# A mixture of experts between two recurrences: items of 96 slots in column tiles, transposed by VectorE, with two items' products interleaved

## Chip, cores, metric

One core of one Trainium2 chip. The metric is the device time of one execution, in microseconds; the kernel before took 10,977.12 us (median of 3 runs, 10,973.88 to 10,981.73).

## The reference, cut to what matters

Four layers follow each other on x of shape (2, 2048, 512), all in fp32: a leaky recurrence, a mixture of experts, a gated recurrence (GRU), and an output layer with weights adapted to a condition. The change touches the second:

```python
xk = x + dxprev * time_maa_k
e_idx = token_ids * 5099 % 16                      # 16 experts, a hash of the token id
pos = position of the token within its expert      # kept while pos < C = 256
buf = zeros((E*C+1, D)).at[slot].set(xk)
h = square(relu(einsum('ecd,edf->ecf', expert_in, w_key)))      # 512 -> 1024
expert_out = einsum('ecf,efd->ecd', h, w_value)                 # 1024 -> 512
r = sigmoid(xr @ w_recept.T)
return r * expert_out[slot]
```

## The kernel before, in words

The 2048 time steps are cut into four quarters of 512 steps and two batch rows, 1024 tokens each. `cond_resid_program` runs: conditioning and routing; the leaky recurrence of the first quarter; then for each quarter m a `mixture`, and between the mixtures a block of `recurrences` that steps the leaky recurrence of quarter m and the GRU of quarter m-1 together (an outer loop, L1164, of three turns after a first one written out); at the end the GRU of the last quarter and the output. The recurrences are written out step by step and fill most of the time; all stages follow each other with a barrier of all engines between them.

`routing` (once, VectorE) gives each token a slot: within its quarter, its rank in its expert. An "item" is one expert's slots of one quarter, 128 of them; a second round of sixteen items would be run where an expert has more than 128 tokens in a quarter (`k.pairs` holds the number of pairs of items, read into registers).

`mixture` is `experts` and then `combine`. `experts` first makes the tokens' rows and scatters them into the DRAM tensor `expert_in` (block c1, L758 on), while SyncE loads the key and value weights of experts 0 and 1. Then comes the loop over pairs of items (block c2, L848 on), which the change rewrites. Each engine has its own queue of instructions, and per item they do this:

- SyncE (L874 to L881) waits until the value product of the item two before has ended, and loads `w_key` (2 MB), `w_value` (2 MB) and the item's rows (256 KB) into the buffers of that parity.
- TensorE transposes the rows (L891), multiplies with the key weights, 128 tokens stationary and 512 columns of weights moving (L898), transposes the squared hidden rows (L904), and multiplies with the value weights (L910).
- VectorE copies the transposed rows out of PSUM (L941), squares (L944), copies the transposed hidden rows (L947) and the output (L950). ScalarE applies ReLU (L923) and issues the store of the output to `expert_out` (L925).

One copy each of `xt`, the ReLU and hidden tiles serves all items, so an item's steps follow one another. `combine` gathers the rows back and adds them.

`matvec` (L119) and `project` (L127) of the recurrences already use column tiles: four matmuls with a stationary tile of at most 32 columns each, at `tile_position=(0, 32*j)`, write to four groups of 32 PSUM partitions, each with 128 moving columns. VectorE's transpose (L706 and others) turns 32x32 blocks.

Of the kernel before, what the change touches and what calls it, by code (L numbers as in the profile page):

```python
# [4 lines left out]
F32 = mybir.dt.float32  # L5
# [27 lines left out]
PASSES = CAP // P  # L33
# [221 lines left out]
def routing(nc, k, dram):  # L255

    with ExitStack() as ctx:
# [22 lines left out]
        late = sb("late", [P, NT])  # L280
        pairs = sb("pairs_f", [1, 2 * NM])
# [13 lines left out]
        def _(pool):  # L295
            pool.iota(iota_e[:], pattern=[[1, E]], base=0, channel_multiplier=0).then_inc(made, 1)
            pool.iota(iota_n[:], pattern=[[P, NT]], base=E * CAP, channel_multiplier=1).then_inc(made, 1)
# [9 lines left out]
        def _(dve):  # L307
# [49 lines left out]
            for q in range(Q):  # L357
# [6 lines left out]
            step(dve.tensor_scalar(late[:], rank[:], float(P), None, ALU.is_gt))  # L364
            step(dve.tensor_scalar(slot[:], ef[:], float(P), -1.0, ALU.mult, ALU.add))
            step(dve.tensor_tensor(slot[:], slot[:], rank[:], ALU.add))
            step(dve.tensor_scalar(dif[:], late[:], float((E - 1) * P), None, ALU.mult))
            step(dve.tensor_tensor(slot[:], slot[:], dif[:], ALU.add))
            dve.tensor_tensor(late[:], late[:], keep[:], ALU.mult).then_inc(late_made, 1)
# [6 lines left out]
            step(dve.tensor_scalar(slot[:], slot[:], -float(E * CAP), None, ALU.add))  # L376
            step(dve.tensor_tensor(slot[:], slot[:], keep[:], ALU.mult))
            step(dve.tensor_scalar(slot[:], slot[:], float(E * CAP), None, ALU.add))
# [3 lines left out]
            step(dve.tensor_reduce(pairs[:].rearrange("p (b m) -> p b m", b=B),  # L382
                                   k.banks[2][0:1, 0:NT].rearrange("p (b m q) -> p b m q", b=B, m=NM), AX_X, ALU.add))
            step(dve.tensor_tensor(pairs[:, 0:NM], pairs[:, 0:NM], pairs[:, NM:2 * NM], ALU.add))
            step(dve.tensor_scalar(pairs[:, 0:NM], pairs[:, 0:NM], 1.0, None, ALU.min))
            step(dve.tensor_scalar(pairs[:, 0:NM], pairs[:, 0:NM], float(E // 2), float(E // 2), ALU.mult, ALU.add))
            step(dve.tensor_copy(k.pairs[:], pairs[:, 0:NM]))

        @block.tensor
        def _(pe):  # L390
            pe.wait_ge(made, 7)
            pe.wait_ge(v, 7)
            flat = hot[:].rearrange("p n e -> p (n e)")
            pe.matmul(k.banks[0][:, :], upto[:], flat, start=True, stop=True)
            pe.matmul(k.banks[1][:, :], ones[:], flat, start=True, stop=True).then_inc(counted, 1)
            pe.wait_ge(late_made, 1)
            pe.matmul(k.banks[2][:, 0:NT], ones[:], late[:], start=True, stop=True).then_inc(late_counted, 1)
# [7 lines left out]
def recurrences(nc, k, dram, leaky, gru, out=None):  # L405
# [7 lines left out]
    with ExitStack() as ctx:  # L413
# [55 lines left out]
        if adapter:  # L469
            @block.sync  # L470
            def _(sp):
# [4 lines left out]
                def clear_slots(p):  # L476

                    for name in ("expert_in", "expert_out"):
                        sp.dma_start(dram[name][bass.ds(p * (2 * P), 2 * P), :].rearrange("(q p) d -> p q d", p=P),
                                     zeros[:].unsqueeze(1).to_broadcast([P, 2, D])).then_inc(zero_out, 16)  # L480
# [4 lines left out]
                sp.dma_start(dram["expert_out"][E * CAP:E * CAP + 1, :], zeros[0:1, :]).then_inc(zero_out, 16)  # L485
# [257 lines left out]
def experts(nc, k, dram, m, recept):  # L743

    tag = k.next_run()
    with ExitStack() as ctx:
# [9 lines left out]
        w_in = [sem(f"m_w_in{s}") for s in range(2)]  # L756
        maa_in, recept_in, shifted, mixed, rows_t, rows_ready, idx_ready, rows_free, xr_mixed, r_ps, r_ready = (sem("m_" + n) for n in (
            "maa_in", "recept_in", "shifted", "mixed", "rows_t", "rows_ready", "idx_ready", "rows_free", "xr_mixed", "r_ps", "r_ready"))  # L758
        with ExitStack() as c1:
# [9 lines left out]
            def _(sp):  # L769
# [3 lines left out]
                for s in range(2):  # L773
                    sp.dma_start(key[s][:], dram["w_key"][s]).then_inc(w_in[s], 16)
                    sp.dma_start(val[s][:], dram["w_value"][s]).then_inc(w_in[s], 16)
# [72 lines left out]
        with ExitStack() as c2:  # L848
            sb2 = lambda n, s: c2.enter_context(nc.sbuf_tensor(n + tag, s, F32))
            xin = [sb2(f"xin{s}", [P, D]) for s in range(2)]  # L850
            xt = sb2("xt", [P, KC, P])
            rel = [sb2(f"relu{h}", [P, 512]) for h in range(FH)]
            sq = [sb2(f"hidden_rows{h}", [P, 512]) for h in range(FH)]
            hid = sb2("hidden", [P, FC, P])
            yo = [sb2(f"yo{s}", [P, D]) for s in range(2)]
            x_in = [sem(f"m_x_in{s}") for s in range(2)]
            y_out = [sem(f"m_y_out{s}") for s in range(2)]
            x_ps, xt_ready, key_ps, rel_ready, sq_ready, hid_ps, hid_ready, val_ps, yo_ready = (
                sem("m_" + n) for n in (
                    "x_ps", "xt_ready", "key_ps", "rel_ready", "sq_ready", "hid_ps", "hid_ready", "val_ps", "yo_ready"))  # L860
            block = c2.enter_context(nc.Block())

            def pairs_of(engine):

                return engine.value_load(k.pairs[0:1, bass.ds(m, 1)], min_val=E // 2, max_val=PASSES * E // 2)

            def slots(name, item):
                return dram[name][bass.ds(item * P, P), :]

            @block.sync  # L870
            def _(sp):
                pairs = pairs_of(sp)
                for s in range(2):
                    sp.dma_start(xin[s][:], slots("expert_in", s)).then_inc(x_in[s], 16)  # L874
                with sp.Fori(0, pairs - 1) as i:
                    for s in range(2):
                        item = 2 * i + s + 2
                        sp.wait_ge(val_ps, 2 * i + s + 1)
                        sp.dma_start(key[s][:], dram["w_key"][bass.ds(item % E, 1)].rearrange("e p a b -> (e p) a b")).then_inc(w_in[s], 16)
                        sp.dma_start(val[s][:], dram["w_value"][bass.ds(item % E, 1)].rearrange("e p a b -> (e p) a b")).then_inc(w_in[s], 16)  # L880
# [359 lines left out]
```

## Time and profile before

| | us |
|---|---|
| median of 3 runs | 10,977.12 |
| profiled execution | 10,955.1 |
| its span (first to last instruction) | 10,953.3 |
| mean granted TensorE clock | 0.986 of full speed |
| TensorE busy | 10,183.5 (93%) |
| VectorE busy | 4,736.8 (43%) |
| ScalarE busy | 2,403.9 (22%) |

Times in rows are microseconds from the first instruction. PE is TensorE's matmuls, PEld its weight loads (they overlap), DVE VectorE, ACT ScalarE, POOL GpSimd, SP SyncE; a name with q is that engine's sequencer. L119 is line 119 of the kernel. In PEclk, 9 is 90% or more of full speed. An fp32 matmul counts as two instructions. A granted clock of 1.00 is 2.4 GHz and 0.50 is 1.2 GHz.

### The profile page before, as it was taken

Reading aid. Unit: us, or ns where it says so; the run is one execution under the profiler, and the core shown is the slowest. Engines: PE = TensorE matmul, PEld = TensorE weight load, DVE = VectorE, ACT = ScalarE, POOL = GpSimd, SP = SyncE. Lnnn points to the kernel's source line nnn. Section 1 sums busy time; section 2 is a strip of 40 time slices with the busy share of each in tenths; the row PEclk is TensorE's granted clock in tenths of the full one; section 3 lists DMA queues with packets and bytes.
Section 4 is the critical chain, followed back from the end, with each engine's and each line's share of the span. In section 5 each row is a group of like instructions: output and inputs, shape, how many; then the busy total and the mean of one; then the engine's idle time right before and its main releaser. Section 6 shows DMA issues by size and latency. Waiting matters only on the chain. (4 is left out here: it accounts for less than half of the span.)

```text
span 10953.3 us, 611383 instructions
## 1 busy us (share of the span) xinstructions
PE 10183.5 (93%) x285198; PEld 8180.6 (75%) x285199; DVE 4736.8 (43%) x19229; ACT 2403.9 (22%) x10971; POOL 313.0 (3%) x739
## 2 busy tenths in 40 slices
PE   6777889999999889999999889999999889999999
PEld 4444449999999559999999469999998457777776
DVE  3333225555555335555555235555555233333333
ACT  1111102222222112222222012222222011111111
POOL 0000000000000000000000000000000000000000
PEclk9999999999999999999999999999999999999999
DMA  2000350000000430000000520000000510000000
GB/s 87 33 33 25 137 198 5 5 5 5 5 5 5 178 151 5 5 5 5 5 5 5 219 109 5 5 5 5 5 5 38 234 65 6 6 6 8 6 6 13
DMA packets 67491, 453.32 MB, mean 41 GB/s; under 512 B 8833, under 2 KB 8833, under 8 KB 39778
## 3 DMA queue, kind: packets, MB, share of 16 engines
q1 hardware_dynamic: 50658, 381.17, 8.9%
q8 instruction: 2213, 36.26, 1.4%
q10 hardware_dynamic: 9216, 16.78, 0.4%
q0 software_dynamic: 5120, 16.78, 0.4%
q14 instruction: 284, 2.33, 0.1%
HBM read 364.30 MB, written 50.40 MB: 38 GB/s over the span
## 5 line engine op out<-in xcount | busy, mean ns | idle before, releaser
L119 PE MATMUL bank<-weights,h_gru 128*2 128x128 f32 x131072 | 4014.2, 274 | 116.1 <-DVE h_gru L725 115.9
L119 PEld LDWEIGHTS bank<-weights,h_gru 128*2 128x2 f32 x131072 | 3453.4, 111 | 417.5 <-DVE h_gru L725 270.2
L119 PE MATMUL bank<-weights,h_leaky 128*2 128x128 f32 (+1 forms) x65536 | 2172.2, 273 | 229.5 <-ACT h_leaky L611 229.5
L119 PE MATMUL bank<-weights,rh_run 128*2 128x128 f32 (+1 forms) x65536 | 2189.0, 274 | 34.5 <-DVE rh_run L708 13.5
L119 PEld LDWEIGHTS bank<-weights,h_leaky 128*2 128x2 f32 (+1 forms) x65536 | 1753.5, 97 | 522.7 <-ACT h_leaky L611 516.0
L119 PEld LDWEIGHTS bank<-weights,rh_run 128*2 128x2 f32 (+1 forms) x65536 | 1607.9, 97 | 586.2 <-DVE rh_run L708 579.1
L706 DVE STREAM_TRANSPOSE r_t_run<-bank 128x128 f32<-128x128 f32 x2048 | 649.2, 317 | 1166.1 <-PE bank L119 1166.1
L723 DVE STREAM_TRANSPOSE h_t_run<-bank 128x128 f32<-128x128 f32 x2048 | 649.2, 317 | 632.1 <-PE bank L119 631.2
L731 DVE STREAM_TRANSPOSE l_t_run<-bank 128x128 f32<-128x128 f32 x2048 | 648.9, 317 | 632.5 <-PE bank L119 508.2
L606 ACT ACTIVATE l_gate_and_h_run<-l_t_run 128x8 f32<-128x8 f32 x2048 | 444.4, 217 | 1793.2 <-DVE l_t_run L731 1793.2
L603 ACT ACTIVATE cand_and_keep_run<-h_t_run 128x8 f32<-128x8 f32 x2048 | 442.9, 216 | 1695.6 <-DVE h_t_run L723 1695.6
L594 ACT ACTIVATE gate_r_run<-r_t_run 128x8 f32<-128x8 f32 x2048 | 429.2, 210 | 1598.1 <-DVE r_t_run L706 1598.1
L710 DVE STREAM_TRANSPOSE z_t_run<-bank 128x128 f32<-128x128 f32 x2048 | 648.7, 317 | 225.4 <-PE bank L119 5.7
L596 ACT ACTIVATE zero_and_z_run<-z_t_run 128x8 f32<-128x8 f32 x2048 | 444.6, 217 | 1366.6 <-DVE z_t_run L710 1366.6
L733 DVE TENSOR_TENSOR_SCAN l_update_run<-l_x_ring_run,l_gate_and_h_run 128x16 f32<-128x16 f32 x2048 | 393.8, 192 | 579.2 <-ACT l_gate_and_h_run L606 579.2
L725 DVE TENSOR_TENSOR_SCAN h_gru<-zero_and_z_run,cand_and_keep_run 128x16 f32<-128x16 f32 x2048 | 393.2, 192 | 577.5 <-ACT cand_and_keep_run L603 577.5
L127 PE MATMUL bank<-weights,g_x_proj_run 128*32 128x128 f32 x12672 | 633.5, 274 | 2.2 <-ACT bank L582 2.2
L708 DVE TENSOR_TENSOR rh_run<-gate_r_run,h_gru 128x8 f32<-128x8 f32 x2048 | 361.2, 176 | 564.0 <-ACT gate_r_run L594 564.0
L718 DVE SCALAR_TENSOR_TENSOR cand_and_keep_run<-zero_and_z_run,h_gru 128x8 f32<-128x8 f32 x2048 | 356.8, 174 | 470.4 <-ACT zero_and_z_run L596 466.1
L611 ACT ACTIVATE h_leaky<-l_update_run 128x8 f32<-128x8 f32 x2048 | 436.0, 213 | 528.7 <-DVE l_update_run L733 528.7
L898 PE MATMUL bank<-weights,xt_run 128*128 128x512 f32 x1024 | 465.4, 608 | 68.8 <-DVE xt_run L941 68.8
L910 PE MATMUL bank<-weights,hidden_run 128*128 128x512 f32 x1024 | 456.6, 599 | 0.0
(159 smaller groups left out, 4128.4 us busy)
## 6 DMA issues: line engine op xcount, KB each, us to landing
weights<-in_w_key SPq DMA_DIRECT2D x64, 2048.0 KB, 8.4
weights<-in_w_value SPq DMA_DIRECT2D x64, 2048.0 KB, 13.1
ada_w_run<-in_w SPq DMA_DIRECT2D x16, 1024.0 KB
xin_run<-expert_in SPq DMA_DIRECT2D x64, 256.0 KB, 13.1
expert_out<-yo_run ACTq DMA_DIRECT2D x64, 256.0 KB, 10.3
weights<-in_wg SPq DMA_DIRECT2D x12, 1024.0 KB, 15.1
weights<-in_ug SPq DMA_DIRECT2D x12, 1024.0 KB, 22.2
acts<-in_x SPq DMA_DIRECT2D x8, 1024.0 KB, 20.2
```

The costliest lines, as they stand in the source:

```text
L119: last = pe.matmul(bank[32 * j:32 * j + m, 0:P], states[:, q, :], w[:, q, j * P:(j + 1) * P], start=False, stop=(q == KC - 1), tile_positi ...
L127: last = pe.matmul(bank[32 * j:32 * j + B * G, 0:P], x[:, q, :], w[:, q, j * P:(j + 1) * P], start=False, stop=(q == KC - 1), tile_positio ...
L596: act.activation(second(times_g[:]), turned(tz, s), ACT.Sigmoid).then_inc(z_gate, 1)
L603: act.activation(first(add_g[:]), turned(th, s), ACT.Tanh).then_inc(cand, 1)
L606: act.activation(first(add_l[:]), turned(tl, s), ACT.Sigmoid).then_inc(l_gate, 1)
L611: act.activation(at(k.h_leaky, u + 1), second(up[:]), ACT.Tanh).then_inc(l_h, 1)
L706: dve.transpose(tr[:], bank[R][p][:, 0:P]).then_inc(pre_r, 1)
L710: dve.transpose(tz[:], bank[Z][p][:, 0:P]).then_inc(pre_z, 1)
L723: dve.transpose(th[:], bank[H][p][:, 0:P]).then_inc(pre_h, 1)
L731: dve.transpose(tl[:], bank[L][p][:, 0:P]).then_inc(l_pre, 1)
L898: last = pe.matmul(k.banks[1 + h][:, :], xt[:, o, :], key[s][:, o, h * 512:(h + 1) * 512], start=(o == 0), stop=(o == KC - 1))
L910: last = pe.matmul(k.banks[5][:, :], hid[:, f, :], val[s][:, f, :], start=(f == 0), stop=(f == FC - 1))
```

## The change

Items get 96 slots, so up to three rounds of items are possible; the DRAM tensors have 3 x 16 x 96 = 4608 slots. The 96 tokens of an item are three groups g of 32. An item's rows are loaded by four DMAs, one for each 128 columns j, into 32 partitions each, so that one VectorE transpose of 32x32 blocks gives `xt` with 32 tokens of group g as a stationary tile. Both products use column tiles: 2 halves x 3 groups x 4 features x 4 tiles. The hidden rows are transposed by VectorE too; TensorE's transposes go. The weights' rows are put in the matching order on the host. Key and value weights have semaphores of their own, every tile of the block has two copies, and TensorE's order becomes: key of item n+1, value of item n, key of item n+2, value of item n+1. ScalarE copies the output out of PSUM and stores it by four DMAs.

The diff, cut to its core:

```diff
+PT = 96
+NGT = PT // 32
+PASSES = -(-CAP // PT)
+SLOTS = PASSES * E * PT
...
-            step(dve.tensor_scalar(late[:], rank[:], float(P), None, ALU.is_gt))
+            for over in range(2):
+                step(dve.tensor_scalar(late[:, over], rank[:], float((over + 1) * PT), None, ALU.is_gt))
...
+            def slots(name, item, j):
+                return dram[name][bass.ds(item * PT, PT), j * P:(j + 1) * P].rearrange("(g r) c -> r g c", r=32)
             @block.sync
+                def load_x(item, s):
+                    for j in range(NG):
+                        sp.dma_start(xin[s][32 * j:32 * j + 32], slots("expert_in", item, j)).then_inc(x_in[s], 16)
+                def next_key(before, s):
+                    sp.wait_ge(key_ps, before * FH + FH)
+                    load_key(before + 2, s)
+                    sp.wait_ge(xt_ready, before + 1)
+                    load_x(before + 2, s)
+                def next_val(before, s):
+                    sp.wait_ge(val_ps, before + 3)
+                    load_val(before + 2, s)
+                load_x(0, 0)
+                load_x(1, 1)
+                sp.wait_ge(key_ps, FH)
+                sp.dma_start(key[0][:], dram["w_key"][2]).then_inc(key_in[0], 16)
+                sp.wait_ge(xt_ready, 1)
+                load_x(2, 0)
+                with sp.Fori(0, less) as i:
+                    next_key(2 * i + 1, 1)
+                    next_val(2 * i, 0)
+                    next_key(2 * i + 2, 0)
+                    next_val(2 * i + 1, 1)
...
             @block.tensor
+                def keys(item, s, loads):
+                    pe.wait_ge(key_in[s], loads)
+                    pe.wait_ge(xt_ready, item + 1)
+                    for h in range(FH):
+                        pe.wait_ge(rel_ready, item * FH + h + 1)
+                        for g in range(NGT):
+                            for q in range(KC):
+                                for j in range(NG):
+                                    last = pe.matmul(k.banks[2 * s + h][32 * j:32 * j + 32, g * P:(g + 1) * P], xt[s][:, g, q, :],
+                                                     key[s][:, q, h * 512 + j * P:h * 512 + (j + 1) * P],
+                                                     start=(q == 0), stop=(q == KC - 1), tile_position=(0, 32 * j), skip_group_check=True)
+                        last.then_inc(key_ps, 1)
+                def values(item, s, loads):
+                    pe.wait_ge(val_in[s], loads)
+                    pe.wait_ge(hid_ready, item * FH + FH)
+                    pe.wait_ge(yo_ready, item + 1)
...
+                keys(0, 0, 16)
+                with pe.Fori(0, less + 1) as i:
+                    keys(2 * i + 1, 1, 16 * i + 16)
+                    values(2 * i, 0, 16 * i + 16)
+                    keys(2 * i + 2, 0, 16 * i + 32)
+                    values(2 * i + 1, 1, 16 * i + 16)
+                keys(less * 2 + 3, 1, less * 16 + 32)
+                values(less * 2 + 2, 0, less * 16 + 32)
+                values(less * 2 + 3, 1, less * 16 + 32)
...
             @block.scalar
+                def relu(item, s):
+                    for h in range(FH):
+                        act.wait_ge(key_ps, item * FH + h + 1)
+                        act.wait_ge(sq_made, item * FH + h + 1)
+                        act.activation(rel[s][:, h], k.banks[2 * s + h][:, 0:NGT * P], ACT.Relu).then_inc(rel_ready, 1)
+                def store(item, s, before):
+                    act.wait_ge(val_ps, item + 3)
+                    act.wait_ge(y_out[s], before)
+                    act.activation(yo[s][:].rearrange("p g c -> p (g c)"), k.banks[4 + s][:, 0:NGT * P], ACT.Copy).then_inc(yo_ready, 1)
+                    act.wait_ge(yo_ready, item + 3)
+                    for j in range(NG):
+                        act.dma_start(slots("expert_out", item, j), yo[s][32 * j:32 * j + 32]).then_inc(y_out[s], 16)
...
             @block.vector
+                def turn_x(item, s, loads):
+                    dve.wait_ge(x_in[s], loads)
+                    dve.transpose(xt[s][:].rearrange("p g q r -> p (g q r)"), xin[s][:].rearrange("p g c -> p (g c)")).then_inc(xt_ready, 1)
+                def turn_hidden(item, s):
+                    for h in range(FH):
+                        dve.wait_ge(rel_ready, item * FH + h + 1 + 2 * FH)
+                        dve.tensor_tensor(sq[s][:, h], rel[s][:, h], rel[s][:, h], ALU.mult).then_inc(sq_made, 1)
+                        dve.wait_ge(sq_made, item * FH + h + 1 + 2 * FH)
+                        if h == 0:
+                            dve.wait_ge(val_ps, item + 1)
+                        dve.transpose(hid[s][:, h].rearrange("p g q r -> p (g q r)"), sq[s][:, h]).then_inc(hid_ready, 1)
...
+                with dve.Fori(0, less + 1) as i:
                     for s in range(2):
+                        turn_hidden(2 * i + s, s)
+                        turn_x(2 * i + s + 2, s, 64 * i + 128)
```

`less` is the number of pairs less two, 6 where there are sixteen items. `val_ps` starts at 2, `sq_made` and `rel_ready` at 4.

## Rows read from the trace of the kernel before

**Rows 1.** The page: busy times, GB/s in 40 slices, instruction queue.
```profile
PE 10183.5 (93%) x285198; PEld 8180.6 (75%) x285199; DVE 4736.8 (43%) x19229; ACT 2403.9 (22%) x10971; POOL 313.0 (3%) x739
...
GB/s 87 33 33 25 137 198 5 5 5 5 5 5 5 178 151 5 5 5 5 5 5 5 219 109 5 5 5 5 5 5 38 234 65 6 6 6 8 6 6 13
...
q8 instruction: 2213, 36.26, 1.4%
```

**Rows 2.** Windows, first expert stage; last columns: granted clock, DMA share, GB/s.
```profile
1265.50:1283.40 17.90, 16.01 (x38) 7.35 (x39) 3.37 (x5) 1.19 (x2) 0.00 (x0) 0.81 0.01 4
1283.40:1550.00 266.60, 235.59 (x660) 109.81 (x659) 59.49 (x90) 17.91 (x30) 0.00 (x0) 1.00 0.63 249
```

**Rows 3.** Timeline: first item's key product, one later item, the last output.
```profile
1267.30 9.78 PE L898 MATMUL bank<-weights,xt_run 128*128 128x512 f32 x16 [0.86 <-DVE xt_run L941]
...
1287.76 7.13 PE L898 MATMUL bank<-weights,xt_run 128*128 128x512 f32 x16 [1.09 <-DVE xt_run L941]
...
1305.56 7.13 PE L898 MATMUL bank<-weights,xt_run 128*128 128x512 f32 x16 [1.09 <-DVE xt_run L941]
...
1554.27 0.34 ACTq L925 DMA_DIRECT2D expert_out<-yo_run  x1
```

**Rows 4.** SyncE's timeline: start and end of the first and last expert stage.
```profile
1262.91 0.82 SPq L874 DMA_DIRECT2D xin_run<-expert_in  x2
1559.11 0.34 SPq L73 DMA_DIRECT2D weights<-in_wz  x1
...
8512.10 0.81 SPq L874 DMA_DIRECT2D xin_run<-expert_in  x2
8807.21 0.34 SPq L73 DMA_DIRECT2D weights<-in_wz  x1
```

**Rows 5.** TensorE's timeline in the recurrences: column tiles, from one step to the next.
```profile
1595.20 1.06 PE L127 MATMUL bank<-weights,l_x_proj_run 128*32 128x128 f32 x32
1596.07 1.93 PE L119 MATMUL bank<-weights,h_gru 128*2 128x128 f32 x64
...
1599.84 0.40 PE L127 MATMUL bank<-weights,g_x_proj_run 128*32 128x128 f32 x8
1600.06 1.93 PE L119 MATMUL bank<-weights,h_gru 128*4 128x128 f32 x64
```

**Rows 6.** Groups by line: busy us, mean ns of one, then idle before.
```profile
L706 DVE STREAM_TRANSPOSE r_t_run<-bank 128x128 f32<-128x128 f32 x2048 | 649.2, 317 | 1166.1 <-PE bank L119 1166.1
...
L944 DVE TENSOR_TENSOR hidden_rows_run<-relu_run 128x512 f32<-128x512 f32 x128 | 88.6, 693 | 472.2 <-ACT relu_run L923 472.2
...
L923 ACT ACTIVATE relu_run<-bank 128x512 f32<-128x512 f32 x128 | 76.4, 597 | 1053.3 <-PE bank L898 1053.3
...
L950 DVE COPY yo_run<-bank 128x512 f32<-128x512 f32 x64 | 44.3, 692 | 413.1 <-PE bank L910 413.1
```

**Rows 7.** DMA queues: windows 1283.4:1550, 1553:1558 (one store), 37:37.5 (128-byte pieces), 1263:1283.
```profile
q1 hardware_dynamic: 6048, 62.39, 58.9%
...
expert_out<-yo_run ACTq DMA_DIRECT2D x15, 256.0 KB, 10.4
...
q10 hardware_dynamic: 144, 0.26, 13.9%
...
expert_out<-yo_run ACTq DMA_DIRECT2D x1, 256.0 KB, 2.0
...
q1 hardware_dynamic: 144, 0.02, 21.6%
...
q8 instruction: 1, 0.02, 0.4%
```

**Rows 8.** Branches at the loops' ends (min/median/max ns), and VectorE behind the outer jump.
```profile
L886 PEldq COMPARE_BRANCH  x32: 76/212/228, 1297.9 to 8794.8; - x32
...
L1164 PEldq COMPARE_BRANCH  x3: 86/3930/4175, 3998.2 to 8834.0; - x3
...
4003.96 0.07 DVE L679 MEMSET zero_and_z_run<- 128x16 f32 x1 [2.03 <-issue]
```

More of the change, by code:

```diff
@@ L755, in experts @@
         key, val = k.key, k.val
-        w_in = [sem(f"m_w_in{s}") for s in range(2)]
+        key_in, val_in = ([sem(f"m_{n}_in{s}") for s in range(2)] for n in ("key", "val"))
         maa_in, recept_in, shifted, mixed, rows_t, rows_ready, idx_ready, rows_free, xr_mixed, r_ps, r_ready = (sem("m_" + n) for n in (
@@ L848, in experts @@
         with ExitStack() as c2:
[L849 to L855, printed above, removed]
+            sb2 = lambda n, s: [c2.enter_context(nc.sbuf_tensor(f"{n}{i}" + tag, s, F32)) for i in range(2)]
@@ L870, in _ @@
             @block.sync
             def _(sp):
[L872 to L880, printed above, removed]
-                        sp.dma_start(xin[s][:], slots("expert_in", item)).then_inc(x_in[s], 16)
+                less = pairs_less_two(sp)
@@ new lines, in _ @@
+                less = pairs_less_two(pe)
+                def keys(item, s, loads):
[10 more added lines that the diff above has]
+                        last.then_inc(key_ps, 1)
@@ new lines, in values @@
+                def values(item, s, loads):
+                    pe.wait_ge(val_in[s], loads)
+                    pe.wait_ge(hid_ready, item * FH + FH)
+                    pe.wait_ge(yo_ready, item + 1)
+                    for g in range(NGT):
+                        for h in range(FH):
+                            for q in range(KC):
+                                for j in range(NG):
+                                    last = pe.matmul(k.banks[4 + s][32 * j:32 * j + 32, g * P:(g + 1) * P], hid[s][:, h, g, q, :],
+                                                     val[s][:, h * KC + q, j * P:(j + 1) * P], start=(h == 0 and q == 0),
+                                                     stop=(h == FH - 1 and q == KC - 1), tile_position=(0, 32 * j), skip_group_check=True)
+                    last.then_inc(val_ps, 1)
@@ L916, in _ @@
-                act.sem_inc(rel_ready, FH)
-                with act.Fori(0, pairs) as i:
-                    for s in range(2):
-                        item = 2 * i + s
-                        for h in range(FH):
-                            act.wait_ge(key_ps, item * FH + h + 1)
-                            act.activation(rel[h][:], k.banks[1 + h][:, :], ACT.Relu).then_inc(rel_ready, 1)
-                        act.wait_ge(yo_ready, item + 2)
-                        act.dma_start(slots("expert_out", item), yo[s][:]).then_inc(y_out[s], 16)
+                less = pairs_less_two(act)
@@ L926, in _ @@
+                relu(0, 0)
+                with act.Fori(0, less + 1) as i:
+                    relu(2 * i + 1, 1)
+                    store(2 * i, 0, 64 * i + 64)
+                    relu(2 * i + 2, 0)
+                    store(2 * i + 1, 1, 64 * i + 64)
+                relu(less * 2 + 3, 1)
+                store(less * 2 + 2, 0, less * 64 + 128)
+                store(less * 2 + 3, 1, less * 64 + 128)
                 for s in range(2):
-                    wait_alone(k, act, y_out[s], pairs * 16 + 16)
+                    wait_alone(k, act, y_out[s], less * 64 + 192)
@@ L951, in experts @@
+                        turn_hidden(2 * i + s, s)
+                        turn_x(2 * i + s + 2, s, 64 * i + 128)
+                for s in range(2):
+                    turn_hidden(less * 2 + 2 + s, s)
     clear_semaphores(nc, sems)
```

131 lines of the change are left out of this document (54 added, 77 removed).

## The prediction

> **What bounds the kernel now.** I read the page first. TensorE is busy 93% of the span. The slices of DMA traffic stand at 5 GB/s for most of it and rise to between 150 and 240 in four places behind the start [rows 1]. These are the four expert stages, so the change acts there and almost nowhere else.
>
> The windows of the first such stage come next [rows 2]: the first item, 17.9 us at a mean granted clock of 0.81; items two to sixteen at 1.00, which is 2.4 GHz. There TensorE is busy 235.6 of 266.6 us and the DMA engines 0.63: neither is full. The timeline says why [rows 3]. One item takes 17.80 us (1287.76 to 1305.56): the key product, 16 instructions of 512 columns in 7.13 us, the value product of as many, then transposes and the waits behind VectorE's and ScalarE's copies (1.09 us ahead of the key product), with nothing else for TensorE to do. The chain is serial. The three loads of an item go out only when the value product before them has ended, so the queue idles between.
>
> SyncE's rows give the stage as a whole: from the first load of rows to the next block's first load, 296.2 us in the first and 295.1 in the last of the four; with the other two 1184.3 us, mean 296.1 [rows 4].
>
> **The change part by part.** *Number of items.* 96 slots instead of 128 could need a second round of sixteen items. I counted the tokens per expert and quarter from the reference's inputs: the largest of the 64 counts is 83. So sixteen items a stage remain, 64 in all, as many as there are output copies now [rows 6].
>
> *TensorE.* Removed per item: 12 transposes and 16+16 instructions of 512 columns. Added: key product 2x3x4x4 = 96 matmuls, value product the same. An fp32 matmul is two instructions, as 8 of the key product now count 16 [rows 3], so 192 instructions a product, each 128 columns on a stationary tile of 32. The trace has this form in the recurrences: 32 instructions from 1595.20 to 1596.07, so 27.2 ns each with four column tiles running together; 8 in 0.22 us say 27.5 [rows 5]. 192 x 27.3 ns = 5.24 us a product, 10.5 us an item, against 17.8.
>
> *The chain between the products.* After a key product: ReLU, square and VectorE's transpose, of 384 columns. The 512-column rows are 597 and 693 ns; a 128-column transpose is 317 ns [rows 6]. Transposing 384 columns isn't in the trace: at least 0.32, at most three of them, 0.95 us; I take 0.95. For the second half that is about 0.45 + 0.52 + 0.95 + 0.4 of signals = 2.3 us (the 1.09 us ahead of a key product hold a 0.69 us copy and 0.4 around it [rows 3]). It is hidden under the other item's product of 5.24 us; were that cover gone, it would cost 2.3 us an item. VectorE's sum is 2 x (0.52 + 0.95) + 0.95 = 3.9 us an item, ScalarE's 3 x 0.45 + 4 issues x 0.34 = 2.7: neither bounds. VectorE's transpose of the item after next, which waits for its load, stands ahead of the next item's squares; that is two products away, so the load has some 10 us.
>
> *Loads.* Key and value buffers are now freed apart, so a load of 2.1 MB goes out after each product and has three products (15.7 us) to land. The queue no longer idles, and what counts is its rate. Items two to sixteen: queue 1 moved 62.39 MB in 58.9% of 266.6 us, so 397 GB/s while it works [rows 7]. 4.19 MB of weights take 10.56 us. The input and output rows are cut into 512-byte pieces: 4 x 96 in and 4 x 96 out. Such pieces aren't in the trace. Bounds: a packet of a 2 KB store takes (13.9% of 5 us x 16)/144 = 77 ns, a 128-byte one (21.6% of 0.5 us x 16)/144 = 12 ns [rows 7]; on the line between them a 512-byte piece takes 25 to 27 ns, and I take 27, since that store and the weights' 16 KB pieces move at nearly one rate per byte (23.6 and 24.8 GB/s an engine). 768 x 27 ns + 128 completion writes x 12 ns, over 16 engines, is 1.39 us. Together 11.95 us an item: above TensorE's 10.5. **The DMA queues become the bound, by a little.** Were a piece as dear as 2 KB, the rows would take 4.0 us and the item 14.6.
>
> *Loop turns.* Now a turn of two items is 176 TensorE instructions and weight loads; it becomes 1536. The page's instruction queue brought 2213 packets of 16.4 KB for 570,397 of them, 258 a packet [rows 1]. In the first turn of the stage one such packet comes, in the window from 1283.4 on the answer has SyncE's and ScalarE's queues alone [rows 7]: the loop stays on the core, and its branch takes 0.21 us. The outer loop's body is tens of thousands long; its taken branch cost 3.93 and 4.18 us, and VectorE, which jumped too, waited 2.03 us more at its next block [rows 8]. Six packets lie between these. The bounds are nothing and 6 turns x (4.05 + 2.03) = 36.5 us a stage. I take nothing, as the short loop kept a block behind and a block ahead, but only just. The Trainium skill ("Runtime: NRT & Kernel Launch", Instruction fetch mechanics) speaks against this change: a taken branch whose target is outside a window of two pages has to fetch it first. By that rule the 1536 instructions are too long, and the sum would be that of the first rival; the same section gives TensorE room for 2048 instructions, by which it would be mine. No row here tells which holds for a body of six packets.
>
> *Start and end of a stage.* From the first issue to the first key product it is now 1267.30 - 1262.91 = 4.39 us [rows 3, 4]. The first rows then come with four issues of 0.41 instead of one, 1.23 more and 5.6 at most; TensorE's transposes go, so I take 4.9. The first key product lost 9.78 - 7.13 = 2.65 us to the lower clock of that item [rows 2, 3]; it will again. At the end: copy and signals 0.8, four issues of 0.34, landing 2.0 [rows 7], then 2.8 to the next block as now (1554.27 + 2.0 to 1559.11) [rows 3, 4]: 7.0 us.
>
> *Elsewhere.* Routing gains four steps of VectorE on 32 columns, at no more than a 128-column transpose's 0.32 us each: I take 1 us, once. Clearing 4608 rows instead of 4096 lies under the first recurrence (33 GB/s in that part of the slices, so the queues are nearly empty [rows 1]).
>
> **The sum.** TensorE's bound: 4.9 + 2.65 + 32 x 5.24 + 7.0 = 182.2 us a stage. The queue's: the first load goes out at 4.9 + 7.9 = 12.8; fourteen items 14 x 11.95 = 167.3; issue and landing 2.4; last value product 5.2; end 7.0: 194.7 us. The larger counts. 296.1 - 194.7 = 101.4, times four 405.6, less 1: 404.6 us. The profiled execution took 10,955.1 (span 10,953.3, with 1.8 around it that stays): 10,550.5. It lies 22 us below the runs' median of 10,977.1, so I say **10,572 us** for a median. By TensorE's bound it would be 10,522.
>
> **Rivals.**
> *The loop is fetched anew at every turn.* For it: the branch of 4 us [rows 8] and a body beyond anything that is seen to stay. Against it: no packet while the present loop turns. TensorE's 182.2 + 36.5 = 218.7 us then exceeds the queue's 194.7: a gain of 77.4 a stage, 10,668. With full DMA queues each fetch may take twice as long: 255 us, 10,813.
>
> *Small pieces are dear.* 14.6 us an item: 12.8 + 204 + 2.4 + 5.2 + 7.0 = 231 us, 10,718. For it: an output store of 9 packets an engine takes 10.4 us behind the weights and 2.0 alone [rows 7], 0.9 us a packet; with 28 packets it would land after some 28 us, and ScalarE must wait for it two items later, which gives 14 us an item too. Against it: the 12 ns piece, and that x and y pieces share both queues.
>
> *TensorE starves for instructions (slower).* A product is 384 instructions and loads, 1.5 packets, and wants one every 3.5 us while the weights fill all DMA engines. Break-even is (296.1 - 7.0 - 4.9 - 2.65)/32 = 8.8 us a product, 5.9 us a packet. At 7 us a packet the stage takes 350 us and the kernel 11,193. Against it: a step of the recurrences runs 64, twice 32 and 8 matmul instructions, 136, and as many loads in 3.99 us [rows 5], a packet every 3.75 us. For it: the DMA engines idle there, and no stretch has both.
>
> *It does less than it says* (TensorE waits, and its clock falls): the present stage keeps the full clock with TensorE busy 88% [rows 2], and mine has 87%, so I give this no chance of its own.
>
> **How the numbers follow.** Chances: forecast 0.56, fetched anew 0.24, dear pieces 0.13, starving 0.07 (0.02 of it mild, within 0.2%). About 0.2% is what a measurement of this kernel can tell from no change. So faster 0.93, same 0.02, slower 0.05. The forecast's own range is 10,515 to 10,610; over the cases 10,510 to 10,780, which leaves out the starving and the worst of the fetched case.
>
> **What would show it.** A stage of 195 us instead of 296; an item of about 12 us; DMA share near 1.0 in it; 27 ns a matmul instruction; TensorE's waits on weights, not on VectorE. No instruction packets in the stage, or six and more a turn if the first rival holds, with gaps of 4 us every second item. A landing of the output store beyond 20 us would show the second, matmuls with gaps every 128 the third. I am wrong if items take over 13 us, or if TensorE waits for hidden rows.

## The result, and the profile after

| | us |
|---|---|
| kernel before, median of 4 runs | 10,979.42 (10,973.88 to 10,981.77) |
| changed kernel, median of 4 runs | 10,589.58 (10,578.40 to 10,592.21) |
| ratio | 0.9644 (95% interval 0.9627 to 0.966) |
| changed kernel, profiled execution / its span | 10,592.15 / 10,590.4 |
| expert stages, before | 296.2 and 295.1 (first, last), mean of four 296.1 |
| expert stages, after | 195.8, 196.0, 201.8, 202.6; mean 199.0 |

The medians differ by 389.8 us; the four stages became 388.1 us shorter. The runs tell no other change. (The two profiled executions differ by 363 only: the one of before lay 24 us below its median, and its stretches between the expert stages were shorter.) The time was forecast at 10,572, 18 us below what was measured. But the stage of 199 us is put together differently from the 194.7 that were predicted.

The page of the kernel after, answering to [rows 1]: TensorE's share is 93% as before, the four peaks of traffic are higher, and the instruction queue brought 45 packets more, for 43,520 more matmuls and loads.

```profile
PE 9892.1 (93%) x306958; PEld 8414.1 (79%) x306959; DVE 4657.3 (44%) x19169; ACT 2422.3 (23%) x11035; POOL 313.4 (3%) x739
...
GB/s 92 28 36 36 112 229 5 5 5 5 5 5 5 199 136 5 5 5 5 5 5 5 283 51 5 5 5 5 5 5 22 312 9 6 8 7 6 7 6 14
...
q8 instruction: 2258, 37.00, 1.4%
```

SyncE's timeline, first and last stage, from the first load of rows to the next block's first load, as in [rows 4]:

```profile
1264.33 3.89 SPq L883 DMA_DIRECT2D xin_run<-expert_in  x8
...
1460.09 0.34 SPq L76 DMA_DIRECT2D weights<-in_wz  x1
...
8241.57 4.37 SPq L883 DMA_DIRECT2D xin_run<-expert_in  x8
...
8444.21 0.34 SPq L76 DMA_DIRECT2D weights<-in_wz  x1
```

Three windows of the first stage, as [rows 2] (length, then busy time and count of PE, PEld, DVE, ACT and POOL, then granted clock, DMA share, GB/s). The middle one is what was aimed at: TensorE busy 122.3 of 123 us at 2.4 GHz, and the DMA engines full as well, 414 GB/s where it was 249. (The DMA share adds up the times of all packets over the time of 16 engines, so that it can pass 1.) In the first window TensorE is idle for 13 of 49 us, in the last for 9 of 24.

```profile
1264.33:1313.00 48.67, 35.40 (x1160) 34.08 (x1164) 10.62 (x19) 4.42 (x9) 0.00 (x0) 0.89 0.65 230
1313.00:1436.00 123.00, 122.29 (x4459) 121.00 (x4452) 29.06 (x56) 17.21 (x35) 0.00 (x0) 1.00 1.02 414
1436.00:1460.09 24.09, 15.47 (x547) 14.62 (x536) 3.23 (x6) 1.97 (x4) 0.00 (x0) 0.91 0.35 127
```

The timeline of the same stage shows where; it answers to [rows 3]. L929 are the key products, L942 the value products, 192 instructions each; in brackets the idle time ahead and what ended it.

```profile
1268.75 12.03 PE L929 MATMUL bank<-weights,xt_run 128*32 128x128 f32 x384 [6.21 <-DVE xt_run L993]
...
1280.59 0.62 PE L942 MATMUL bank<-weights,hidden_run 128*32 128x128 f32 x12
...
1283.05 3.70 PE L942 MATMUL bank<-weights,hidden_run 128*32 128x128 f32 x128 [1.84 <-issue]
...
1289.28 1.61 PE L942 MATMUL bank<-weights,hidden_run 128*32 128x128 f32 x50 [2.52 <-issue]
...
1299.49 5.03 PE L942 MATMUL bank<-weights,hidden_run 128*32 128x128 f32 x128 [3.02 <-issue]
...
1305.98 1.73 PE L942 MATMUL bank<-weights,hidden_run 128*32 128x128 f32 x54 [1.46 <-issue]
...
1307.57 5.45 PE L929 MATMUL bank<-weights,xt_run 128*32 128x128 f32 x192
...
1312.83 5.43 PE L942 MATMUL bank<-weights,hidden_run 128*32 128x128 f32 x192
...
1318.07 5.43 PE L929 MATMUL bank<-weights,xt_run 128*32 128x128 f32 x192
...
1442.21 10.91 PE L942 MATMUL bank<-weights,hidden_run 128*32 128x128 f32 x378 [1.61 <-issue]
```

From 1307 on a product starts every 5.24 us (1312.83 to 1318.07), two an item: 10.5 us. In the first turn of the loop, up to 1307, both value products are broken up after 12 instructions and again after 128, and the first one behind the loop (1442.21) after 6. "Issue" means that TensorE waited for nothing that the profile shows as data. The gaps don't follow the data, they follow the code: 128 matmuls and as many weight loads are the 256 instructions of one packet. After the gap of 3.02 us the granted clock also falls, and the next 128 matmuls take 5.03 us instead of 3.70 (granted clock 0.72 from 1299.50 to 1304.50).

The instruction queue agrees. It brought six packets in the stretch from 1275 to 1308. From 1316 to 1425, five turns of the loop, there is no row for it: that window has the two queues of data alone, the larger of which is shown. The loop's own branch, on line 948, took 214 ns in the median and 243 at most. So the body of 1536 instructions stays on the core once it has been fetched, and the fetching costs. In the whole stage twelve packets of code came: eight up to the start of the second turn, four behind the loop.

```profile
q8 instruction: 6, 0.10, 1.1%
...
q1 hardware_dynamic: 7304, 43.26, 96.1%
...
L948 PEldq COMPARE_BRANCH  x28: 76/214/243, 1307.0 to 8415.8; - x28
```

Groups by line in the first stage (busy us, mean ns, then idle ahead): 10.5 us of gaps ahead of value products. (In the other three stages the gaps stand mostly ahead of key products, and make 8.1, 10.0 and 9.1 us.) VectorE's transpose of 384 columns is 578 ns, a square 529, a ReLU 492; they answer to [rows 6].

```profile
L942 PE MATMUL bank<-weights,hidden_run 128*32 128x128 f32 x3072 | 89.8, 275 | 10.5 <-issue 10.5
L929 PE MATMUL bank<-weights,xt_run 128*32 128x128 f32 x3072 | 88.4, 275 | 6.9 <-DVE xt_run L993 6.8
...
L1002 DVE STREAM_TRANSPOSE hidden_run<-hidden_rows_run 128x384 f32<-128x384 f32 x32 | 18.5, 578 | 2.5
L998 DVE TENSOR_TENSOR hidden_rows_run<-relu_run 128x384 f32<-128x384 f32 x32 | 16.9, 529 | 15.2 <-ACT relu_run L965 15.2
L965 ACT ACTIVATE relu_run<-bank 128x384 f32<-128x384 f32 x32 | 15.7, 492 | 76.8 <-PE bank L929 76.8
```

In the third and fourth stage something else is added: from the middle of the stage on, key products wait mostly 0.5 to 0.9 us for the transpose of rows that land late, and an item takes 11.3 us or a little more instead of 10.5 (6040.99 to 6052.28). The DMA engines are as full as in the first stage, but move 407 GB/s, at which the 4.59 MB of an item take 11.3 us (last row).

```profile
6040.99 5.45 PE L929 MATMUL bank<-weights,xt_run 128*32 128x128 f32 x192 [0.55 <-DVE xt_run L993]
6046.25 5.43 PE L942 MATMUL bank<-weights,hidden_run 128*32 128x128 f32 x192
6052.28 5.45 PE L929 MATMUL bank<-weights,xt_run 128*32 128x128 f32 x192 [0.60 <-DVE xt_run L993]
...
6029.00:6086.00 57.00, 53.51 (x1924) 52.12 (x1920) 13.43 (x26) 7.65 (x16) 0.00 (x0) 1.00 1.02 407
```

### The profile page after: what moved, and what is told of

It is laid out like the page before. It is cut to its first block and busy times, and to the rows that moved or that the text cites. A ratio compares the mean times of both kernels' runs of the same rounds, so it can differ in the third digit from the quotient of the medians.

```text
span 10590.4 us, 655847 instructions
## 1 busy us (share of the span) xinstructions
PE 9892.1 (93%) x306958; PEld 8414.1 (79%) x306959; DVE 4657.3 (44%) x19169; ACT 2422.3 (23%) x11035; POOL 313.4 (3%) x739
## 5 line engine op out<-in xcount | busy, mean ns | idle before, releaser
L929 PE MATMUL bank<-weights,xt_run 128*32 128x128 f32 x12288 | 362.3, 278 | 59.1 <-DVE xt_run L993 32.7
L929 PEld LDWEIGHTS bank<-weights,xt_run 128*32 128x32 f32 x12288 | 344.9, 112 | 72.2 <-issue 70.9
```

Of the source, the lines that this page charges most:

```text
L929: last = pe.matmul(k.banks[2 * s + h][32 * j:32 * j + 32, g * P:(g + 1) * P], xt[s][:, g, q, :], key[s][:, q, h * 512 + j * P:h * 512 + (j ...
```

## The experiments

Each against the kernel before on the same chip; "stage" is the mean of the four in the profiled execution. Where no interval stands, it was a single run. The changed kernel's own stage was 199.0 and 198.5 us in its two profiled executions.

| run | stage, us | kernel, us | before, us | ratio (95% interval) |
|---|---|---|---|---|
| changed kernel, again | 198.5 | 10,594.57 | 10,978.95 | 0.9647 (0.9631 to 0.9664) |
| half of the partitions loaded | 200.5 | 10,615.1 | 10,999.12 | 0.965 |
| weights in 4-KB pieces | 207.3 | 10,643.5 | 10,999.12 | 0.9679 (0.9663 to 0.9696) |
| an eighth of the bytes | 182.6 | 10,513.54 | 10,974.7 | 0.958 |
| half of the bytes | 190.3 | 10,547.55 | 10,974.7 | 0.961 |
| TensorE's loop as straight code | 267.0 | 10,883.14 | 10,999.12 | 0.989 |
| 128 slots | 356.3 | 11,209.77 | 10,974.7 | 1.021 |
| products in serial order | 221.0 | 10,673.65 | 10,974.7 | 0.9728 (0.9712 to 0.9744) |
| rows first | 196.1 | 10,598.65 | 10,999.12 | 0.9637 (0.962 to 0.9653) |
| rows first, again | 196.3 | 10,581.96 | 10,978.95 | 0.964 (0.9623 to 0.9656) |
| loads paired | 200.0 | 10,597.57 | 10,978.95 | 0.9655 (0.9639 to 0.9671) |
| loads paired, warmed | 201.2 | 10,603.32 | 10,978.95 | 0.9655 (0.9639 to 0.9671) |

**What makes the gaps: fewer bytes, on half of the partitions.**

```diff
-sp.dma_start(key[s][:], dram["w_key"][bass.ds(item % E, 1)].rearrange("e p a b -> (e p) a b"))
+sp.dma_start(key[s][0:64], dram["w_key"][bass.ds(item % E, 1), 0:64].rearrange("e p a b -> (e p) a b"))
```

and `w_value` alike.

> Each load of weights inside the expert stages brings only the first 64 of the 128 partitions (packets of 16 KB as before, half as many); the other half keeps an older expert's weights, so the output is another. Nothing else is changed. Theory A (instruction packets queue behind the weights' packets on the DMA engines, so TensorE stands still at each block of code that it meets for the first time in a stage): the gaps of 1.5 to 3.2 us in the first turn and the tail shrink to below 0.5 us or so, the stage falls from 199.0 us (mean of four) to about 183, the sum of TensorE's own terms. Theory B (a fetch of code takes as long by itself, whatever else the DMA engines do): the gaps stay at their size and the stage falls only by the waits for late rows in stages three and four, to about 195. Theory C (the queue is the bound and the gaps are only where it shows): the stage falls to 183 as well; this run does not tell A from C.

Neither theory A nor B got its test, as the DMA engines were not relieved. The window of the steady turns has half the GB/s at the same share: 1.04.

```profile
1315.00:1440.00 125.00, 124.28 (x4528) 122.98 (x4524) 29.71 (x57) 17.68 (x36) 0.00 (x0) 1.00 1.04 224
...
L942 PE MATMUL bank<-weights,hidden_run 128*32 128x128 f32 x3072 | 94.3, 284 | 13.5 <-issue 13.5
```

The gaps in the first stage even grew, to 13.5 us. It does say that the rate in bytes is not what counts.

**Smaller pieces.**

```diff
-sp.dma_start(key[s][:], dram["w_key"][bass.ds(item % E, 1)]...)
+for q in range(KC):
+    sp.dma_start(key[s][:, q:q + 1], dram["w_key"][bass.ds(item % E, 1), :, q:q + 1]...)
```

> The same bytes in the same order, but each 2-MB load inside the stages is four DMAs of 512 KB whose packets are 4 KB instead of 16 KB. Theory A: a block of code then waits behind packets a quarter as long; the gaps fall from 1.5 to 3.2 us to below 1 us each, the stage from 199.0 to about 185 to 188 us, the kernel by 45 to 55 us, to about 10,540 us. Theory B: the gaps stay, stage 199 us. Theory C (queue bound): the gaps may go, but TensorE then waits as long for weights, stage 199 us.

Theory A fell in this form: 11.6 us of gaps in the first stage. And the waits for rows, some 6 us at the stage's start in the changed kernel too, grew to 11.3, so the version is slower than the change itself.

```profile
L945 PE MATMUL bank<-weights,hidden_run 128*32 128x128 f32 x3072 | 91.8, 277 | 11.6 <-issue 11.6
L932 PE MATMUL bank<-weights,xt_run 128*32 128x128 f32 x3072 | 91.2, 279 | 11.3 <-DVE xt_run L996 11.3
```

**Really lighter loads**, on all partitions: `key[s][:, 0:1, 0:512]` and `val[s][:, 0:1]` for an eighth, `[:, 0:KC // 2]` and `[:, 0:FC // 2]` for half.

> Each load of weights inside the stages brings one eighth of its bytes, on all 128 partitions (packets of 2 KB); the rest of the buffers keeps an older expert's weights, so the output is another. Instructions are as before. The run with half the partitions did not lighten the DMA engines (their share stayed at 1.04), and 4-KB packets left the gaps as they were, so packets' length is out. Theory A2 (a fetch of code is slowed by full DMA engines, however their bytes are cut): the gaps of 1.5 to 4 us in the first turn shrink to the 0.3 us that the tail shows when the loads are over, and the stage falls from 199 to 184 to 187 us. Theory B (a fetch has that latency by itself): gaps as before, stage 195 to 197 us (only the late rows go).

> As the run with an eighth, with half of the bytes of each load on all 128 partitions (packets of 8 KB); the other half of the weights is an older expert's. The DMA engines should then be some 55% busy in the steady turns. Theory A2: gaps between those of the full load and those of the eighth, stage 186 to 193 us. Theory B: stage 195 to 197 us.

With an eighth the gaps are gone (1.0 us), the DMA share is 0.31, and the stage is 182.6 us. With half the share in the steady turns is 0.77, not the 0.55 that was expected; the gaps stay at 9.2 us in the first stage (some 28 us in the four, where the changed kernel has 38), and the stages are 193.6, 189.3, 188.8 and 189.4. The rows are those of the eighth, steady window and groups, then of the half.

```profile
1315.00:1420.00 105.00, 105.00 (x3839) 104.23 (x3835) 28.28 (x50) 14.75 (x30) 0.00 (x0) 1.00 0.31 87
...
L942 PE MATMUL bank<-weights,hidden_run 128*32 128x128 f32 x3072 | 87.4, 273 | 1.0 <-issue 0.9
```

```profile
L942 PE MATMUL bank<-weights,hidden_run 128*32 128x128 f32 x3072 | 89.7, 275 | 9.2 <-issue 9.1
```

Theory B (the fetch has this latency whatever else goes on) is out: the same code met for the first time costs 1.0 us of gaps beside light loads and 10.5 beside full ones. Theory C (the gaps are only where a full queue shows) goes with the half: there the queue isn't full, rows are waited for only at the start (6.0 us), and the gaps are there. Theory A2 holds, though not in proportion: half the bytes still leave most of the gaps.

The traces show where the time of a fetch goes. A packet of code isn't slower beside full loads: the six from 1275 to 1308 took 0.88 to 1.10 us each, those of the run with an eighth 0.88 to 1.40. It begins late. Six windows of the changed kernel, each from the first matmul of a block of 128 to the start of the next packet:

```profile
1277.43:1280.62 3.19, 3.19 (x128) 3.19 (x122) 0.00 (x0) 0.49 (x1) 0.00 (x0) 1.00 0.90 370
1283.05:1286.83 3.78, 3.70 (x128) 3.49 (x128) 0.91 (x2) 0.00 (x0) 0.00 (x0) 1.00 0.99 362
1289.28:1290.43 1.15, 1.15 (x44) 1.15 (x47) 0.00 (x0) 0.00 (x0) 0.00 (x0) 1.00 0.23 51
1292.77:1297.04 4.27, 3.69 (x134) 3.42 (x125) 1.38 (x3) 0.98 (x2) 0.00 (x0) 1.00 0.90 352
1299.50:1303.55 4.05, 4.05 (x100) 3.84 (x104) 0.00 (x0) 0.00 (x0) 0.00 (x0) 0.66 0.95 405
1306.00:1307.33 1.33, 1.33 (x50) 1.33 (x53) 0.41 (x1) 0.00 (x0) 0.00 (x0) 1.00 0.00 0
```

Four packets began 3.2 to 4.3 us after their block, with a DMA share of 0.90 to 0.99, and behind each of these stands one of the four gaps of the first turn. Two began after 1.15 and 1.33 us, where the loads paused (0.23 and 0.00), and there is no gap. From a packet's start to the first matmul of its code it is 2.3 to 2.5 us (1280.62 to 1283.05), and a block runs for 3.5: by these numbers a start later than about 1.1 us begins to show. With an eighth of the bytes the packets began after 0.7 to 1.3 us, and once after 2.17, which is where its one gap lies. What holds a packet's start back is open; the pieces' length isn't it, between 4 and 16 KB.

**Code that is never met twice.** TensorE's loop of seven turns becomes straight code (`for i in range(TURNS)`, with `TURNS = E // 2 - 1`).

> TensorE's loop of seven turns is written out as straight code, 10,752 instructions and loads, so that no part of it is met twice in a stage; every other engine keeps its loop. This serves only 16 items a stage, which is what these inputs have. If the loop's code stays on the core after its first turn (as the single instruction packet in its turns two to seven says), each further turn now costs what the first does, about 11 us more: 6 x 11 = 66 us a stage, about 265 us, and the kernel near 10,855 us with 6 packets of code in each turn. If the loop had been fetched at every turn anyway, nothing changes. Should a fetch under full queues cost less in the middle of the loop than in the first turn, the stage lies between.

The stage grew by 68.0 us, 11.3 for each of the six further turns, where 66 was expected. Groups by line, first stage:

```profile
L943 PE MATMUL bank<-weights,hidden_run 128*32 128x128 f32 x3072 | 112.7, 305 | 65.8 <-issue 65.8
```

The gaps are 65.8 us instead of 10.5; a matmul's mean rises from 275 to 305 ns, with the lower clock after gaps. So turns two to seven run on kept code in the changed kernel, and that is worth 68 us a stage.

**One size: 128 slots** (`PT = 128`), a body of 2048 instructions and the waits.

> 128 slots an item in four groups of 32 instead of 96 in three; everything else of the change stays. A product is then 256 instructions and 256 weight loads, 6.99 us at 27.3 ns, and the loop's body has 2048 of both, eight packets of code, with the waits a little over. If a body of this size stays on the core, the stage is 199 + 32 x 1.75 = 255 us, less some of the late rows, and the kernel some 10,815. If it doesn't, each of the six further turns fetches its eight packets as the straight line did, at 1.5 us or more each, 12 us or more a turn: 70 to 100 us more a stage, 325 to 355 us, the kernel at 11,100 or above, slower than before the change.

The stage is 356.3 us and the kernel slower than before the change, by 2%. All the parts of the change are in it; its rows, products and body are a third longer, and the 255 us hold the longer products. Its loop branch took 3.55 us in the median, and from 1330 to 1600, about six turns, 57 packets of code came. Rows of line 948, and of the queues in that window:

```profile
L948 PEldq COMPARE_BRANCH  x28: 83/3550/5696, 1315.4 to 9028.7; - x28
...
q8 instruction: 57, 0.93, 1.4%
```

The body of six packets stays, that of a little over eight doesn't. With the stays-on-core price, 255 us, the same code would have been 40 us a stage faster than before; without it, it is 60 slower.

**The order of the products alone undone:** each item's value product straight behind its key product.

```diff
-keys(2 * i + 1, 1, 16 * i + 16)
 values(2 * i, 0, 16 * i + 16)
+keys(2 * i + 1, 1, 16 * i + 16)
```

and so on for all pairs, with loads, ReLU and stores to match.

> The third part of the change undone alone: TensorE writes each item's key product and value product one after the other (loads, ReLU and stores reordered to match), with 96 slots, column tiles and VectorE's transposes kept. What the prediction said hides under the other item's product, 2.3 us of ReLU, square and transpose, now stands open in each item: the trace of after shows 1.7 us from a ReLU's start to its transpose's end, some 2.0 with the signals. If that is so, the stage grows by 16 x 2.0 = 32 us less what the gaps of the first turn take up anyway, to 225 to 232 us, and the kernel by 105 to 130 us, to about 10,710. If the order of the products matters little (the chain is hidden otherwise, or the queue bounds), the stage stays under 205 us.

The stage is 221.0, a little below what was expected. The steady item takes 12.54 us (1391.39 to 1403.93), 2.0 more than interleaved, as forecast; 16 x 2.0 = 32, of which the late rows and the gaps, which now lie partly inside the waits, give 10 back. The rest of the gain, from 296.1 to 221.0 us, lies in the smaller items in column tiles, the transposes moved to VectorE and the loads that go out earlier; these were not undone one by one.

```profile
1391.39 5.45 PE L942 MATMUL bank<-weights,hidden_run 128*32 128x128 f32 x192 [1.88 <-DVE hidden_run L1002]
...
1403.93 5.45 PE L942 MATMUL bank<-weights,hidden_run 128*32 128x128 f32 x192 [1.86 <-issue]
```

**Rows ahead of the key weights.**

```diff
-sp.wait_ge(key_ps, before * FH + FH)
-load_key(before + 2, s)
 sp.wait_ge(xt_ready, before + 1)
 load_x(before + 2, s)
+sp.wait_ge(key_ps, before * FH + FH)
+load_key(before + 2, s)
```

> The rows of an item are asked for ahead of the key weights that follow them, not behind them. If the waits of 0.6 to 0.7 us for rows in the second half of stages three and four are only the place of the rows in the queue, they go, and these two stages fall from about 202 to 198 us, the kernel by 8 to 10 us. If the queue is full by then and is the bound (theory C), TensorE waits as long for key weights instead and nothing changes. The gaps in the first turn stay under both.

> The changed kernel as it is, on the same chip and in the same rounds as the next three, so that these can be set against it: ratio to before 0.9644 again, within 0.002; stages of 196 to 203 us.

> Rows ahead of the key weights, as measured before: the stages 196 us instead of 199, the kernel some 12 us (0.1%) below the changed kernel of the same rounds; at the edge of what can be told.

The waits for rows in the loop went (in the third stage the idle time behind rows is 5.5 us, the one at the start, where it was 9.4), and the stage fell to 196.1 and 196.3 us. Beside the changed kernel in the same rounds it is 12.6 us lower by the medians, with intervals that overlap: the lowest of the kernels here that do the whole computation, but not told apart from the change.

**Quiet for the fetch.** Each key load put off by one product, to go out with a value load; then TensorE kept busy ahead of the stage as well.

```diff
+def next_pair(before, s):
+    sp.wait_ge(xt_ready, before + 1)
+    load_x(before + 2, s)
+    sp.wait_ge(val_ps, before + 2)
+    load_key(before + 2, s)
+    load_val(before + 1, 1 - s)
```

```diff
+for n in range(WARM):        # 24
+    pe.matmul(k.banks[6][:, 0:P], k.ident[:], k.ident[:], start=True, stop=True)
 keys(0, 0, 16)
```

> Rows first, and each key load put off from the end of its own key product to the end of the value product that follows, where it goes out together with the value load. From the second key product to the end of the first value product of a stage the DMA engines are then nearly quiet while TensorE meets new code. If full DMA engines are what slows the fetch (the runs with an eighth and with half of the bytes say so), the gaps of the first value product, 1.8 and 2.5 us, shrink to 0.5 or less, those of the second stay, and the stage falls from 196 (rows first) to about 190 to 192; 28 loads at 5.55 us, 27 of them from 22 us after the stage's start on, would end 172 us after it, just in time for the last value product. If the queue is the bound after all, the 5 us of quiet come back as a wait for the last loads and the stage stays at 196. The kernel 20 to 30 us below the changed kernel, or 10.

> As the run with paired loads, and 24 matmuls of the identity on itself into a bank that nobody reads, ahead of the stage's first key product, where TensorE now stands idle for some 6 us and comes back at the lower clock. The granted clock of the first 10.7 us, 0.68 now, should be near 1.00, and the first two key products take 10.5 us instead of 12.0 to 13.4: 1.5 to 2.7 us a stage, 6 to 11 in all. If their 96 further instructions bring the fetch of the key product's code forward too little or push it back, or the matmuls aren't done when the rows land, the gain is nothing.

Paired loads do what they should to the first value product: of its two gaps, 1.84 and 2.52, one of 1.57 is left (timeline below). But then TensorE waits for key weights at every item. The queue, busy throughout at 416 GB/s, gives one item in 11.02 us (1359.72 to 1436.88, seven items), and TensorE needs 10.5.

```profile
1284.85 5.11 PE L937 MATMUL bank<-weights,hidden_run 128*32 128x128 f32 x178 [1.57 <-issue]
...
1359.72 5.45 PE L924 MATMUL bank<-weights,xt_run 128*32 128x128 f32 x192 [0.30 <-DMA weights<-in_w_key]
...
1436.88 5.45 PE L924 MATMUL bank<-weights,xt_run 128*32 128x128 f32 x192 [0.33 <-DMA weights<-in_w_key]
```

So nothing is gained: the quiet comes back as a wait, and the stage of 200.0 us is above both values that were expected. The 24 matmuls raised the clock (0.69 to 0.84 from 1264 to 1275, and 1.00 in the key products behind them), but lasted 7.24 us, beyond the rows' landing, and their code moved the packets' limits, so that a gap of 3.35 us broke the second key product. The stage is no shorter.

## Why the prediction was right, and where its steps missed

**The saving in TensorE's work** was as forecast. A product is 5.24 us, an item 10.5; the chain of ReLU, square and transpose hides (undone, it costs 2.0 us an item, 2.3 were said); the transpose of 384 columns is 578 ns, inside its bounds of 320 to 950; the end of the stage took 7.0 us (last matmul at 1453.1, next block at 1460.1), the start 4.4 for 4.9, the lower clock 1.4 in the first stage (11.84 from the first key product to the value product behind the second, 1268.75 to 1280.59, instead of 10.48) for 2.65. TensorE's sum of 182.2 us a stage was met by the run with light loads: 182.6.

**"The DMA queues become the bound, by a little"** is the step that was mis-sized. 11.95 us an item was said; the queue running full gives one in 11.0. The rate of 397 GB/s came from a stretch where the queue starts and stops, and the pieces were put on top of it; full, the engines move 414 to 416 GB/s with the pieces in it, and 4.59 MB an item are 11.0 us. A piece itself costs about what was taken, 27.5 ns in the mean; the term that was too dear is the weights', whose 16-KB packets took 658 ns in that stretch and 619 in the full queue; no run shows why. With 11.0, the queue's stage is 12.8 + 154.3 + 2.4 + 5.2 + 7.0 = 181.7 us, equal to TensorE's. In the first two stages TensorE's 10.5 us set the pace almost to the end, because the loads start two items ahead and fall back by 0.5 an item; in the last two the full queue moved only 404 to 407 GB/s, some 11.3 us an item, the slack was used up by the middle, and rows came late. So there the queue did become the bound, at 11.3 and for half a stage; no run shows why it moved less there.

**"I take nothing" for the loop's turns** is right for turns two to seven and wrong for the first. It was weighed whether the loop stays, and not what its first turn and the code behind it cost when the DMA engines are full: 10.5 us of gaps in the first stage. This is the third rival's mechanism, not everywhere, but in the four or five places of a stage where TensorE meets new code beside full loads, mostly at 1.3 to 3.2 us each. Against it the prediction had set the recurrences, which take a packet every 3.75 us without a gap; that holds beside quiet engines, as the eighth showed, and not beside loads.

So the forecast stood 12.5 us above TensorE's sum for a queue that is not that slow (14 x 0.95 = 13 us of its term are not there), and the stage stands 16.4 above it (199.0 - 182.6) for gaps and late rows, nearly all of which go when the loads are light. Two misses of like size and opposite sign left the total near: that it came out within 18 us of the forecast is luck. Of what was to show it, the DMA share (1.02) and the 27 ns came, and the absence of code packets only in turns two to seven; the item of 12 us didn't, gaps every 128 matmuls, which were to show the third rival, stand in the first turn, and TensorE waited for code and for rows, not for weights.

**The rivals.** Fetched anew: no, for this body; yes, for one a third longer, and then at a higher price than was said (a branch of 3.55 us and gaps, 100 us a stage). Starving: not in the loop; in the straight code, where every block is new, a packet took 5.4 us ((21.0 + 11.3)/6), below the break-even of 5.9, and the stage stayed 29 us shorter than before. The Trainium skill ("Runtime: NRT & Kernel Launch", Instruction fetch mechanics) has a taken branch fetch its target when that lies outside a window of two pages; by that the 1536 instructions would not have stayed, and the rows of line 948 decide against it here. The same section's room of 2048 instructions for TensorE agrees with both runs: 1536 stay, 2048 with the waits beside them don't. Dear pieces: no, a store behind the weights lands after 7 us, not 28. The clock: no part, beyond the gaps.

## What to carry to other kernels

Where a loop's body is made longer, ask two things: whether it still stays on the core, and what its first pass costs beside the transfers that run then; with 128 slots, products and body a third longer, the gain of 3.6% became a loss of 2.1%, where the longer products alone were expected to leave 1.5%. A queue's rate is read from a stretch where it is full; a share and a rate from a stretch with pauses, with small pieces added on top, came out 8% too slow. When two bounds lie within a few per cent, as TensorE and the queue here at 182, relief for one can come back as a wait on the other, as it did with the paired loads: ask for the third thing that both hide.

## What the runs showed that was not expected

A load into 64 of the 128 partitions keeps the DMA engines busy as long as the whole load: 224 GB/s at a share of 1.04 against 414 at 1.02. In the steady turns a 16-KB packet took 1.19 us in the mean there, and 0.62 in the changed kernel. Why was not tried.

Cutting the weights from 16-KB into 4-KB pieces slowed the kernel. In the first stage the queue's rate fell by little (16.19 MB from 1340 to 1380 against 16.61 in the changed kernel), in the third by more (377 GB/s from 6000 to 6100, where the changed kernel moved 407 from 6029 to 6086). Rows were late from the middle of the first stage on and from some 75 to 85 us into the others.
